# First four tiles projected four to a weight slice, with raw keys and queries copied out, and state times queries on quarters of the array

## The edit

The first four tiles' slices of each weight are multiplied for two tiles at first and for all four as banks come free. Raw k and q of these tiles are copied by ScalarE into SBUF buffers not yet in use (Wo, sT, outt, xf), and squares and scalings read the copies. Warm-up matmuls on zeros are added, the clip of the first four tiles moves to GpSimd, loads and the fifth tile's steps are reordered. The state is kept compact (Sb) and multiplied on 64x64 quarters, ahead of the masked scores, into two banks; the rows of Wo are permuted on the host for it.

```diff
+    def raw(kind, t, c0, c1):
+        if kind == "k":
+            return Wo[:, t * 2 * D + 2 * c0:t * 2 * D + 2 * c1].bitcast(F32)
+        if t == 0:
+            return sT[:, 2 * c0:2 * c1].bitcast(F32)
+        if t == LEAD - 1:
+            return slot(outt, 5, OS, c0, c1)
+        return slot(xf, t + 1, XS, c0, c1)
...
 # TensorE: context(t)
+            if not first:
+                for i in range(4):
+                    for half in range(2):
+                        p = 2 * i + half
+                        for h01 in range(2):
+                            head = slice(64 * h01, 64 * h01 + 64)
+                            rows = slice(64 * (h01 ^ half), 64 * (h01 ^ half) + 64)
+                            s0 = ((t - 1) % 2) * 512 + p * 64
+                            c0 = (t % KS) * D + p * 128
+                            pe.matmul(into[half][rows, i * 128:(i + 1) * 128], Sb[head, s0:s0 + 64],
+                                      qT[head, c0:c0 + 128], start=(i == 0), stop=True, skip_group_check=True)
...
-                            ins = pe.matmul(into[rows, i * 128:(i + 1) * 128], Spad[:, s0:s0 + 64],
-                                            qT[:, c0:c0 + 128], start=False, stop=True)
...
 # TensorE: the lead-in
+        pe.wait_ge(zeros_done, 1)
+        busy(20)
         pe.wait_ge(ident_done, 1)
         turn_x(0)
+        busy(2)
         turn_x(1)
-        slices("v", Wv, (0, 1), value_slice)
-        for t in range(2, LEAD):
-            xnT_ready(t)
-            project("v", Wv, t, 0)
-            project("v", Wv, t, 1)
-        slices("y", Wf, (0, 1), ffn_slice)
+        busy(3)
+        slices("v", Wv, (0, 1), 0, 4, value_slice)
+        turn_x(2)
+        turn_x(3)
+        slices("v", Wv, (0, 1), 4, 5, value_slice)
+        slices("v", Wv, (2,), 0, 5, value_slice)
+        slices("v", Wv, (3,), 0, 5, value_slice)
+        slices("v", Wv, (0, 1, 2, 3), 5, 8, value_slice)
+        slices("y", Wf, (0, 1), 0, 3, ffn_slice)
+        slices("y", Wf, (2, 3), 0, 3, ffn_slice)
+        slices("y", Wf, (0, 1, 2, 3), 3, 8, ffn_slice)
+        slices("k", Wk, (0, 1), 0, 4, key_slice)
         first_betas()
-        for t in range(2, LEAD):
-            project("y", Wf, t, 0)
-            project("y", Wf, t, 1)
-        slices("k", Wk, (0,), key_slice)
-        for t in range(1, LEAD):
-            project("k", Wk, t, 0)
-            project("k", Wk, t, 1)
-        slices("q", Wq, (0,), query_slice)
-        for t in range(1, LEAD):
-            project("q", Wq, t, 0)
-            project("q", Wq, t, 1)
+        slices("k", Wk, (2, 3), 0, 4, key_slice)
+        slices("k", Wk, (0, 1, 2, 3), 4, 8, key_slice)
+        slices("q", Wq, (0, 1), 0, 4, query_slice)
+        slices("q", Wq, (2, 3), 0, 4, query_slice)
+        slices("q", Wq, (0, 1, 2, 3), 4, 8, query_slice)
 # then tile 4: k q scores(0) v context(0) y mix(0)  ->  v y scores(0) k context(0) q mix(0)
...
 # ScalarE
+        def keep(kind, t):
+            for j in range(2):
+                act.wait_ge(bank_full, fill[(kind, t, j)] + 1)
+                act.copy(raw(kind, t, j * 512, j * 512 + 512), bank((kind, t, j))).then_inc(frees[kind + "_raw"], 1)
...
-            for par in range(2):
-                rows = slice(64 * par, 64 * par + 64)
-                dst = Spad[rows, (t % 2) * D:(t % 2 + 1) * D].rearrange("p (a c) -> p a c", c=128)
-                ins = act.copy(dst[:, :, 64 * par:64 * par + 64],
-                               pS[rows, :].rearrange("p (a c) -> p a c", c=64))
-            ins.then_inc(spad_ev, 1)
+            act.copy(Sb[:, (t % 2) * 512:(t % 2 + 1) * 512], pS[:, :]).then_inc(spad_ev, 1)
...
 # GpSimd
-        pool.memset(Spad[:, :], 0.0).then_inc(spad_zero, 1)
...
+        pool.dma_start(bias[:, :], fbi_hbm.broadcast_to([128, D])).then_inc(bias_landed, 16)
         for W, hbm, landed in ((Wk, wk_hbm, wk_landed), (Wq, wq_hbm, wq_landed)):
...
+        for t in range(LEAD):
+            pool.wait_ge(frees["y_ev"], 2 * t + 2)
+            pool.tensor_scalar(slot(outt, t, OS), slot(outt, t, OS), CLIP, -CLIP,
+                               ALU.min, ALU.max).then_inc(first_clipped, 1)
+        pool.wait_ge(frees["kh_done"], 2 * LEAD)
         pool.wait_ge(qT_landed[0], 16)
         for i in range(NT):
             pool.dma_start(Wo[:, i * D:(i + 1) * D], wo_hbm[i * 128:(i + 1) * 128, :]).then_inc(wo_landed[i], 16)
...
 # SyncE
-        sp.wait_ge(wv_landed[NT - 1], 16)
+        sp.wait_ge(wf_landed[NT - 1], 16)
         load(LEAD)
-        sp.dma_start(bias[:, :], fbi_hbm.broadcast_to([128, D])).then_inc(bias_landed, 16)
         load(LEAD + 1)
```

More of the change, by code:

```diff
@@ L75, in bank_tables @@
         first("v", "v_ev", t)
-    for t in range(2):
+    for t in range(LEAD):
         first("y", "y_ev", t)
     add(("b", 0), 7, "z_done", 1)
-    for t in range(2, LEAD):
-        first("y", "y_ev", t)
     for t in range(LEAD):
-        first("k", "kh_done", t)
+        first("k", "k_raw", t)
     for t in range(LEAD):
-        first("q", "qh_done", t)
+        first("q", "q_raw", t)
     def score(t):
@@ L96, in bank_tables @@
         if t == LEAD:
+            pair("v", "v_ev", t)
+            pair("y", "y_ev", t)
+            score(0)
             pair("k", "kh_done", t)
+            context(0)
             pair("q", "qh_done", t)
[L99 to L102, removed]
             pair("w", "w_add", 0)
@@ L175, in build_program @@
     ctxT = nc.alloc_sbuf_tensor("ctxT", [128, CS * D], BF16)
-    Spad = nc.alloc_sbuf_tensor("Spad", [128, 2 * D], BF16)
+    Sb = nc.alloc_sbuf_tensor("Sb", [128, 2 * 512], BF16)
     outt = nc.alloc_sbuf_tensor("outt", [128, OS * D], F32)
@@ L233, in build_program @@
     doubled = new_sem("doubled")
-    spad_zero = new_sem("spad_zero")
     compared = new_sem("compared")
@@ L237, in build_program @@
     clipped = new_sem("clipped")
+    first_clipped = new_sem("first_clipped")
+    zeros_done = new_sem("zeros_done")
     x_in = new_sem("x_in")
@@ L247, in build_program @@
     frees = {n: new_sem(n) for n in ("x_turned", "z_done", "kh_done", "qh_done", "v_ev", "y_ev", "w_add",
-                                      "masked", "ctx_ev")}
+                                      "masked", "ctx_ev", "k_raw", "q_raw")}
     def slot(buf, t, n, c0=0, c1=D):
         return buf[:, (t % n) * D + c0:(t % n) * D + c1]
+    def raw(kind, t, c0, c1):
[6 more added lines that the diff above has]
+        return slot(xf, t + 1, XS, c0, c1)
     def turns(t, n, first=0):
@@ L285, in turn_x, with slices @@
             ins.then_inc(bank_full, 1)
[L287 to L291, removed]
+        def slices(kind, W, tiles, d0, d1, there):
+            for di in range(d0, d1):
+                there(di)
                 for t in tiles:
@@ L303, in slices, with busy @@
                             ins.then_inc(bank_full, 1)
+        def busy(n):
+            for _ in range(n):
+                pe.matmul(pS[:, :], sT[:, 0:128], sT[:, 0:512], start=True, stop=True)
         def value_slice(di):
-            if di >= 4 and di - 2 < LEAD:
-                turn_x(di - 2)
             pe.wait_ge(wv_landed[di], 16)
@@ L348, in mix @@
                 pe.wait_ge(frees["ctx_ev"], 2 * t + 2)
-                for p in range(PAIRS):
+                for c in range(PAIRS):
+                    p = 2 * (c % 4) + c // 4
                     if t == 0 and j == 0:
                         pe.wait_ge(wo_landed[p], 16)
-                    ins = pe.matmul(b, slot(ctxT, t, CS, p * 128, p * 128 + 128),
+                    ins = pe.matmul(b, slot(ctxT, t, CS, c * 128, c * 128 + 128),
                                     Wo[:, p * D + j * 512:p * D + j * 512 + 512],
-                                    start=(p == 0), stop=(p == PAIRS - 1))
+                                    start=(c == 0), stop=(c == PAIRS - 1))
                 ins.then_inc(bank_full, 1)
@@ L377, in context @@
                 pe.wait_ge(spad_ev, t - t // CH)
+            into = [claim(("c", t, 0)), claim(("c", t, 1))]
+            if not first:
[9 more added lines that the diff above has]
+                                      qT[head, c0:c0 + 128], start=(i == 0), stop=True, skip_group_check=True)
@@ L378, in context @@
             for half in range(2):
-                into = claim(("c", t, half))
-                pe.wait_ge(frees["masked"], 4 * t + 2 * half + 2)
                 for i in range(4):
-                    p = 4 * half + i
+                    p = 2 * i + half
+                    if i % 2 == 0:
+                        pe.wait_ge(frees["masked"], 4 * t + 2 * (i // 2) + 2)
                     for h01 in range(2):
-                        rows = slice(64 * h01, 64 * h01 + 64)
+                        rows = slice(64 * (h01 ^ half), 64 * (h01 ^ half) + 64)
@@ L385, in context @@
                         v0 = (t % KS) * D + p * 128 + 64 * h01
[L386 to L393, removed]
```

(177 more changed lines are left out.)

## What the kernel has to compute

```python
# x: (16, 2048, 1024); H = 16 heads of 64
xn = layernorm(x)
q, k = l2norm(xn @ Wq), l2norm(xn @ Wk)          # per head
v    = xn @ Wv
beta = sigmoid(xn @ Wb + bb)                      # one per position and head
out  = (tril(q @ k.T) * beta) @ v                 # linear attention: no softmax
ffn  = clip((xn @ sign(weights).T) * scale + bias, -100, 100)
return x + out @ Wo + ffn
```

## The kernel as it stood

| what | before |
|---|---|
| time, median of 3 | 668.18 us |
| profiled execution: its time; span of its slowest core | 667.18 us; 665.5 us |
| spans of the 8 cores | 660.0 to 665.5 us |
| TensorE matmul busy | 636.4 us, 96% |
| VectorE, ScalarE, GpSimd busy | 437.4 us, 272.0 us, 52.3 us |
| chain that ended last: TensorE, DMA, VectorE | 82%, 8%, 4% |
| TensorE busy in 10:20, 20:30, 30:40, 40:50 us | 6.74, 9.31, 7.33, 7.58 us |
| granted clock in 30:40, 40:50, 90:100, 100:110 us | 0.94, 0.55, 0.84, 0.82 of full |
| TensorE busy in 60:70 and 90:100 us | 8.80, 6.63 us |
| TensorE busy in 160:640 us | 479.56 us of 480 |

### Its profile

How to read it: one execution, slowest core, us unless ns; L and a number is a source line. 1 busy time by engine, 2 the same in 40 slices (tenths; PEclk the granted TensorE clock), 3 DMA queues, 4 the chain that set the end, 5 groups by cost and what they waited for, 6 DMA issues and landing times.

```text
span 665.5 us, 14353 instructions; the slowest of 8 cores (660.0 to 665.5 us)
## 1 busy us (share of the span) xinstructions
PE 636.4 (96%) x4832; PEld 311.6 (47%) x4832; DVE 437.4 (66%) x820; ACT 272.0 (41%) x629; POOL 52.3 (8%) x79
## 2 busy tenths in 40 slices
PE   2969979999999999999999999999999999999997
PEld 1424434555555454555544445554545555454553
DVE  6167777667666766666677666667666666766565
ACT  3303333543444344444443444444444443444440
POOL 6050020001010000000000000000000000000000
PEclk9969998999999999999999999999999999999999
DMA  7999798486575555555655665556545665655534
GB/s 166 209 294 170 114 154 202 89 191 97 128 180 116 128 109 118 130 128 129 118 126 122 104 128 135 130 109 125 130 107 132 128 129 111 131 91 99 111 80 111
DMA packets 117382, 88.26 MB, mean 133 GB/s; under 512 B 99648, under 2 KB 99648, under 8 KB 117312
## 3 DMA queue, kind: packets, MB, share of 16 engines
q1 hardware_dynamic: 106800, 58.22, 37.7%
q0 software_dynamic: 10512, 29.14, 25.1%
HBM read 55.12 MB, written 16.78 MB: 108 GB/s over the span
## 4 chain that ended last, share of the span: by engine, by line
PE 82%; DMA 8%; DVE 4%; ACT 2%; POOL 2%; issue 2%; ACTq 0%; DVEq 0%; SPq 0%; POOLq 0%
PE pB L340 57%; PE pB L352 16%; DMA outt<-wfT 4%; DMA Wk<-wk 3%; PE pB L367 3%; PE pB L387 3%; PE pB L394 2%; PE pS L403 1%; DVE ssq L685 1%; DVE ssk L685 1%; DVE qh L698 1%; PE pB L332 1%; POOL Wv L895 1%; POOL Wk L905 1%; ACT sq L520 1%
## 5 line engine op out<-in xcount | busy, mean ns | idle before, releaser
L352 PE MATMUL pB<-Wo,ctxT 128*128 128x512 bf16 x512 | 115.7, 379 | 1.1 <-ACT ctxT L542 0.9
L340 PE MATMUL pB<-Wq,xnT 128*128 128x512 bf16 x488 | 114.7, 380 | 0.0
L340 PE MATMUL pB<-Wk,xnT 128*128 128x512 bf16 x488 | 110.3, 380 | 0.0
L340 PE MATMUL pB<-Wv,xnT 128*128 128x512 bf16 x472 | 109.0, 385 | 0.0
L340 PE MATMUL pB<-Wf,xnT 128*128 128x512 bf16 x472 | 106.7, 379 | 0.0
L520 ACT ACTIVATE sq<-pB 128x512 f32<-128x512 f32 x126 | 74.6, 597 | 60.1 <-PE pB L340 55.9
L731 DVE TENSOR_TENSOR sT<-pB,mask 128x512 bf16<-128x512 f32 x128 | 79.1, 679 | 0.8 <-PE pB L367 0.4
L352 PEld LDWEIGHTS pB<-Wo,ctxT 128*128 128x128 bf16 x512 | 49.8, 98 | 61.1 <-issue 1.6
L685 DVE TENSOR_REDUCE ssq<-sq 128x8 f32<-128x512 f32 x64 | 43.3, 684 | 46.7 <-ACT sq L520 46.7
L340 PEld LDWEIGHTS pB<-Wv,xnT 128*128 128x128 bf16 x472 | 46.7, 99 | 57.5 <-issue 3.4
L340 PEld LDWEIGHTS pB<-Wf,xnT 128*128 128x128 bf16 x472 | 45.7, 98 | 54.5
(11 more groups left out here) (84 smaller groups left out, 532.7 us busy)
## 6 DMA issues: line engine op xcount, KB each, us to landing
xf<-x SPq DMA_DIRECT2D x32, 512.0 KB, 4.4
outt<-x POOLq DMA_DIRECT2D x31, 512.0 KB, 6.0
out<-outt SPq DMA_DIRECT2D x31, 512.0 KB, 2.8
outt<-wfT POOLq DMA_DIRECT2D x8, 512.0 KB, 26.2
Wv<-wv POOLq DMA_DIRECT2D x8, 256.0 KB, 15.7
Wk<-wk POOLq DMA_DIRECT2D x8, 256.0 KB, 17.6
Wq<-wq POOLq DMA_DIRECT2D x8, 256.0 KB, 26.6
Wo<-wo POOLq DMA_DIRECT2D x8, 256.0 KB, 10.1
```

The source lines that it names most:

```text
L340: ins = pe.matmul(b, slot(xnT, t, XTS, di * 128, di * 128 + 128), W[:, di * D + j * 512:di * D + j * 512 + 512], start=(di == 0), stop=(di ...
L352: ins = pe.matmul(b, slot(ctxT, t, CS, p * 128, p * 128 + 128), Wo[:, p * D + j * 512:p * D + j * 512 + 512], start=(p == 0), stop=(p == P ...
```

## Expected

The prediction took TensorE to bound the kernel nearly everywhere (82% of the span in the chain of waits). It summed 8 us from the lead-in and 4 us from the quarters to 12 us, giving 656 us, range 648 to 663.

## Timing with the edit

The kernel now needs 0.67% more time.

The changed kernel takes 672.94 us (median of 4 runs, 672.09 to 674.29), the kernel before 668.6 us beside it: a ratio of 1.0067, 95% interval 1.0044 to 1.0089. The change makes the kernel slower by 0.7%. The profiled execution took 672.37 us; its slowest core is core 2 with 670.6 us, the others have 663.8 us and more.

What follows compares the result with a forecast made beforehand.

Steps and rivals of the forecast that it cites:

- the quarters: State times queries: 16 state matmuls in 0.22 to 0.35 us instead of 0.43, about 4 us over 30 tiles.
- the lead-in: Stretch up to the first output projection's end, forecast near 104 us instead of 112.5: a gain of 8 us.
- The step that failed: Lead-in: copies free PSUM banks sooner, so the first four tiles' query projections end about 10 us sooner, near 77 us.
- Wo's late landing: End of lead-in: Wo, asked for after the first query transpose, makes the first output projection wait some 5 us.
- Faster starts of v and y: Start of lead-in: landed slices feed four tiles, two x loads leave Wf's stretch, the 1.75 us memset goes; no separate size.
- The strongest way to a slower time: First output projection waits about 15 us more for Wo and quarters don't overlap: 671 us; slower given 0.04.

## Review

### Why the prediction was wrong

A gain of 12 us was forecast: 4 us from the quarters and 8 us from the lead-in. The first came out at 3.8 us; the second had the wrong sign: the rest of the change costs some 8 us.

The main cause of the slower time is the new handling of k and q of the first four tiles. With it taken back alone (projected tile by tile, squared and scaled straight from the PSUM banks in the old order) and everything else of the change kept, the kernel took 664.27 us instead of 672.94: 3.8 us below the kernel before instead of 4.3 us above it. Which part of it costs most, the copies or the order of ScalarE's and VectorE's work around them, stays open: with the projection tile by tile put back alone the kernel took 671.76 us.

**The step that failed** is that copies would free the banks sooner, TensorE's query projections would end about 10 us sooner, and the rest would follow. TensorE's projections do end sooner, by about 4 us (tile 4, the first tile behind these four, starts at 83.6 us in the mean of the cores after a 3.6 us wait, so near 80.0, against 84.1). That is about what Wf's last slice landed sooner (40.8 us instead of 45.4); those of Wk and Wq landed no sooner (59.4 and 71.7 us instead of 59.3 and 71.3). But the projections don't set the lead-in. The chain of ScalarE and VectorE behind them does: squares, sums, reciprocal roots and scalings of eight tiles one after the other, which the chain of waits of the kernel before already showed between 62.5 and 98 us. The prediction read that chain as what frees banks, and so as something that copies remove. Copies remove none of it, and add 16 copies of some 0.6 us each to ScalarE.

With four tiles to a weight slice all k tiles end together, and copies of raw k stand ahead of the first squares and between them: the first sum starts at 67.1 instead of 60.7 us in the mean, and from there to the first scaled query it takes 19.7 instead of 17.6 us. (Some 3 us of the late start come from elsewhere: with k and q as before it is at 63.7 us, and the 8 us were won back all the same.) The first query is 8.5 us late, Wo is asked for 9.2 us late, and the fourth query is 12.9 us late. ScalarE reaches the copy that frees the first query bank only when the k chain is through, and TensorE waits 3.6 us for it. That TensorE starts tile 4 no later is thus no help: tile 4 takes 32.4 us instead of 25.1, waiting for masked scores, the context's copy, Wo or the keys behind a load of x.

It isn't the first query alone. With k and q projected tile by tile and the copies kept, it was scaled at 82.5 us, only 1.2 us later than in the run that won the 8 us back (81.3), and the kernel still took 671.76 us. There the later queries lagged (the fourth 99.4 us, against 91.7), and so did what their buffers hold up: the second tile's raw queries lie in the buffer of tile 6's x, whose load was asked for at 92.4 us instead of 87.6 and landed at 107.8 instead of 96.7. VectorE waited 5.5 us for it in the mean, with tile 4's keys behind.

**Wo's late landing** was foreseen as a wait of 5 us; seven of the eight cores wait 3.0 to 4.4 us for it. As a mechanism it was right, but it is a link and not the cause. The sum around it was too short even so: projections that end near 77 us and a transposition 10 us later put the request for Wo near 87 us, no sooner than before on that core (86.4), where the last slice landed 17 us later, at 103.4; an output projection that ends at 104 leaves hardly any time to multiply it. The median landing of one slice, 10.1 us, isn't the landing of all eight. With Wo asked for before the first query's transposition its wait vanished, TensorE waited 11.1 us for that transposition, and the kernel took 674.62 us. With the statistics that wait for the load of x moved back, the wait for Wo took over, and it took 671.78 us. With tile 4 in its old order on all engines it took 673.11 us. In each of these the raw copies stayed, and the first query was as late as in the changed kernel (86.7 to 88.3 us).

**Faster starts of v and y** were counted as time won. They aren't: where k and q are as before, the new warm-up, load order and four-tile v and y give 664.27 us, against 664.16 us for the kernel before with the quarters alone. Where k and q are as before, their chain starts at 63.7 us, later than the 60.7 us before the change, so the earlier v and y didn't bring k forward.

**The quarters** were put at 0.08 to 0.21 us in each of 30 tiles, 4 us. Alone on the kernel before they took 664.16 us against 667.91, a gain of 3.8 us (ratio 0.9938, 0.9918 to 0.9959), and tiles 5 to 30 of the changed kernel are 3.2 us shorter on TensorE, 0.12 us each. In the trace the 16 state matmuls take 0.35 us up to the next matmul, the upper end of what was assumed (0.22 to 0.35 us), but not for the reason behind that end. It came from reading the state update as one matmul each 22 ns; the 0.36 us of that row include the last weight load's own 0.11 us, and the single records show two matmuls each 32 ns. On quarters four matmuls start 3 ns apart and four more 56 ns later, so the overlap was complete; what makes 0.35 of 0.22 us is the start (80 ns for the first step) and the way back to column halves (156 ns). The Trainium skill, "TensorEngine Tiling (Array Packing)", Theoretical Speedup, gives up to 2x for each small dimension. The trace agrees in the pace (four matmuls in 56 ns, where column halves with as many columns do two), but over the whole stretch the gain is 0.43 to 0.35 us, 1.2x.

**The strongest way to a slower time** was named as Wo making the output projection wait 15 us more, together with quarters that don't overlap, 671 us. (By the forecast's own terms, 656 with 15 and 4 us added, these would give 675.) The time came near the number named by luck; the reason didn't: the quarters do overlap, and Wo was waited for 3.0 to 4.4 us on seven cores.

### What to carry to other kernels

When an engine's idle time ends with a buffer coming free, ask what chain frees it and how long that chain is. A copy that frees the buffer sooner moves the wait to the chain's end, and adds its own work to an engine of that chain. An early mark of a chain is not the chain: undoing the projection of four tiles at once, alone, brought the first query 4.3 us forward and the time 1.2 us, which is inside the intervals. Follow the chain to its last member and to the buffers that it holds: a buffer lent out as a store ties its next load to whoever reads the store. A bundle of edits can hide a gain: here 3.8 us were inside a kernel 4.3 us slower, and one run of each half showed both.

### What the runs showed of the hardware that was not expected

Matmuls on the four quarters of the array start 3 ns apart, and the next four, with 128 columns each, follow after 56 ns; on column halves two of 128 columns start each 56 ns, and two of 64 columns each 32 ns. At full clock the columns set the pace, and quarters halve the time. What they lost here stands at the ends, the same within 1 ns in each of 26 tiles on the cores looked at: 80 ns instead of 56 for the first step, and 156 ns from the last group to the first matmul on column halves. That is 0.12 us of the 0.35, so the sixteen gained 1.2x where the pace gives 2x. A merged row of a timeline hides this: its length divided by its count is no distance of starts.

Moving a 4 MB weight load (read as float32) ahead of a 128x1024 transposition made TensorE wait 9.8 to 13.2 us for it on the eight cores: asked for 3 us after the load, the transposition landed 0.4 to 0.5 us after the load's last slice on each of them. Behind the transposition, seven of the eight cores waited 3.0 to 4.4 us for the weight.
